# Expert results scattered to token order, output filled with x beforehand and finished by accumulating DMAs

## The chip, the cores and the metric

One Trainium2 chip, all 8 cores. Each core works on one of the 8 sequences with its own copy of the weights; nothing is exchanged. The metric is the device time of the slowest core, in microseconds (us).

## The reference, cut to what matters

For x of shape [8, 2048, 1024] in f32:

```python
xn = layernorm(x)                       # per token
# retention: 16 heads of 64, decay mask, no softmax; group norm over (time, head); then @ Wout
s  = attention(xn, Wq, Wk, Wv, gn_weight, gn_bias, Wout)
# mixture of experts: 16 experts, each token picks 4
combine = route(xn)                     # [T, 16], 4 weights per token, the rest 0
out = 0
for e in range(16):
    y_e = silu(xn @ w_gate[e].T) * (xn @ w_up[e].T) @ w_down[e].T
    out = out + combine[:, e:e+1] * y_e
return x + s * silu(out)
```

The last line is where this change lies: the sum of a token's four weighted expert results, its SiLU, the product with s, and the addition of x.

## The kernel before

All instructions of an engine are written out by hand, engine by engine, with semaphores between them. The order in each engine's program is the order of execution. The stages, for the 2048 tokens (16 tiles of 128) of a core:

1. Layer norm and the V projection; the normalised tokens go to memory as bf16 (`xnr`, `xn_d`).
2. Q and K projections and the attention, 32 iterations. In the gaps VectorE computes the routing (`rt_*`, called by `routing(i)`). It gives every token four slots in a table of 79 blocks of 128 places (`NB = 79`). Each block belongs to one expert, so blocks are padded. `rt_tokens` (i = 23) copies the table of token numbers `TOK` out of PSUM bank 7, where TensorE has put it together from one-hot products (`token_table`). `SLI` holds the slots of each token. Meanwhile GpSimd's queue converts the down weights from f32 to bf16 in memory (`convert`, L312).
3. The expert stage: 79 blocks in the order `ORDER`, which goes round five weight slots, each slot walking through its own run of blocks. For block i TensorE does the gate products (L557), up (L566), the transposes of the next block's tokens (L547), the down products of block i-1 (L590) and the transposes of h (L575). ScalarE and VectorE evict one half each of the result into `yb[i % 5]` (L1179, L1022). In the first four blocks the attention's output projection (L614) is done beside it.
   - GpSimd issues for each step i: `rows(i + 2)` (L303, an indirect gather of 128 token rows of 2 KB from `xn_d`, after the transposes of block i-4), the gather of gate and up weights of block i (L295, after the up products of the slot's former block) and the down weights of block i-1. A weight gather whose expert is the one already in the slot has all indices out of bounds and moves nothing. New experts come to all five slots at about the same time.
   - SP issues for each block, once both halves are evicted (`a_ye`, `v_ye`), the write of `yb` to the block's 128 rows of `y_d` (L276). Blocks 76 and 77 also let it load the first x tiles, the rest follow (L263).
   - An eviction into `yb[i % 5]` waits until the write of block i-5 has landed (`d_ys`).
4. The tail, 16 tiles of 128 tokens. When all results have landed and TensorE is through, GpSimd gathers for each tile four times 128 rows of 2 KB by `SLI` (L370), into one of four buffer sets. TensorE sums them with diagonal matrices of the weights (`z_sum`, L645), ScalarE takes SiLU (L1188), VectorE multiplies by s (L1071) and adds x (L1077), SP stores (L280). Four output buffers `of`.

## Time and profile before

| | |
|---|---|
| median of 3 runs | 991.8 us (991.42 to 994.88) |
| the profiled execution | 991.42 us |
| span of its slowest core (core 0) | 989.9 us |
| spans of the cores | 958.1 to 989.9 us |
| TensorE (PE) busy | 845.4 us, 85% |
| VectorE (DVE) busy | 383.4 us, 39% |
| ScalarE (ACT) busy | 348.8 us, 35% |
| GpSimd (POOL) busy | 323.5 us, 33% |
| software queue (GpSimd's DMAs) | 125.65 MB, 66.4% of 16 engines |
| hardware queue (SP's DMAs) | 60.06 MB, 17.5% of 16 engines |

A busy share is an average over four stages with different limits. The bytes of a DMA that converts f32 to bf16 are counted as written, so it reads twice as many. The rows that the prediction rests on stand in their own section below: slices of the span, waits, instructions in order of time, DMA queues and busy time by stretch.

### The profile page before, as it was taken

Reading aid. Unit: us, or ns where it says so; the run is one execution under the profiler, and the core shown is the slowest. Engines: PE = TensorE matmul, PEld = TensorE weight load, DVE = VectorE, ACT = ScalarE, POOL = GpSimd, SP = SyncE. Lnnn points to the kernel's source line nnn. Section 1 sums busy time; section 2 is a strip of 40 time slices with the busy share of each in tenths; the row PEclk is TensorE's granted clock in tenths of the full one; section 3 lists DMA queues with packets and bytes.
Section 4 is the critical chain, followed back from the end, with each engine's and each line's share of the span. In section 5 each row is a group of like instructions: output and inputs, shape, how many; then the busy total and the mean of one; then the engine's idle time right before and its main releaser. Section 6 shows DMA issues by size and latency. Waiting matters only on the chain.

```text
span 989.9 us, 16641 instructions; the slowest of 8 cores (958.1 to 989.9 us)
## 1 busy us (share of the span) xinstructions
PE 845.4 (85%) x5314; PEld 414.0 (42%) x5314; DVE 383.4 (39%) x848; ACT 348.8 (35%) x597; POOL 323.5 (33%) x348
## 2 busy tenths in 40 slices
PE   1789998999997899999968999979999959963444
PEld 1334354545554344455534555535555425531111
DVE  3324147878853343322212233322223213241543
ACT  1334345555565222333323333323333313320211
POOL 0000011020021321354434544534455415207773
PEclk9899999999997999999989999989999979995887
DMA  8999899999999997596999375995567983779996
GB/s 210 276 275 257 145 110 101 105 113 159 124 137 112 197 214 197 100 274 152 226 240 220 89 168 161 208 240 160 127 163 160 205 242 92 186 258 330 297 302 213
DMA packets 64226, 186.76 MB, mean 189 GB/s; under 512 B 23632, under 2 KB 24912, under 8 KB 57616
## 3 DMA queue, kind: packets, MB, share of 16 engines
q0 software_dynamic: 40384, 125.65, 66.4%
q1 hardware_dynamic: 23760, 60.06, 17.5%
q8 instruction: 47, 0.77, 0.3%
q14 instruction: 35, 0.29, 0.1%
HBM read 529.81 MB, written 50.07 MB: 586 GB/s over the span
## 4 chain that ended last, share of the span: by engine, by line
PE 61%; DMA 21%; DVE 6%; issue 5%; POOL 4%; ACT 1%; SPq 1%; DVEq 0%; POOLq 0%; ACTq 0%
DMA arena<-wgu,arena 13%; PE parena L557 11%; PE parena L566 11%; PE parena L590 11%; PE parena L614 6%; PE parena L425 4%; POOL arena L370 4%; PE parena L434 4%; PE parena L393 3%; DMA arena<-x 3%; PE parena L547 3%; DMA arena<-y,arena 2%; PE parena L401 2%; DMA arena<-xT 2%; DVE arena L664 2%
## 5 line engine op out<-in xcount | busy, mean ns | idle before, releaser
L557 PE MATMUL parena<-arena 128*128 128x512 bf16 x632 | 156.3, 392 | 31.1 <-DMA arena<-wgu,arena 29.4
L566 PE MATMUL parena<-arena 128*128 128x512 bf16 x632 | 152.3, 385 | 0.0
L590 PE MATMUL parena<-arena 128*128 128x512 bf16 x632 | 149.3, 379 | 2.3 <-DVE arena L1028 1.3
L1016 DVE TENSOR_TENSOR arena<-arena,parena 128x512 bf16<-128x512 f32 x79 | 54.4, 688 | 240.0 <-PE parena L566 236.9
L303 POOL DMA_INDIRECT arena<-xnr,arena x79 | 76.1, 963 | 195.6 <-PE parena L547 172.0
L1155 ACT COPY arena<-parena 128x1024 bf16<-128x1024 bf16 x79 | 79.9, 1011 | 122.1 <-PE parena L547 122.1
L295 POOL DMA_INDIRECT arena<-wgu,arena x79 | 78.5, 994 | 83.2 <-PE parena L566 47.5
L557 PEld LDWEIGHTS parena<-arena 128*128 128x128 bf16 x632 | 59.7, 100 | 93.4 <-issue 39.4
L1022 DVE CAST arena<-parena 128x512 bf16<-128x512 f32 x79 | 54.7, 692 | 111.5 <-PE parena L590 111.5
L1168 ACT ACTIVATE arena<-parena 128x512 f32<-128x512 f32 x79 | 47.2, 597 | 141.2 <-PE parena L557 141.2
L566 PEld LDWEIGHTS parena<-arena 128*128 128x128 bf16 x632 | 62.9, 100 | 77.6 <-issue 5.7
L295 POOL DMA_INDIRECT arena<-wdb,arena x78 | 77.2, 990 | 44.8 <-issue 21.3
L645 PE MATMUL parena<-arena 128*128 128x512 bf16 x128 | 43.2, 502 | 55.8 <-DMA arena<-y,arena 55.8
L370 POOL DMA_INDIRECT arena<-y,arena x64 | 67.6, 1057 | 50.0 <-DMA y<-arena 30.8
L590 PEld LDWEIGHTS parena<-arena 128*128 128x128 bf16 x632 | 58.4, 98 | 59.0 <-issue 2.8
L312 POOL DMA_DIRECT2D wdb<-wd x32 | 16.8, 525 | 174.2 <-DMA wdb<-wd 174.2
L1179 ACT CAST arena<-parena 128x512 bf16<-128x512 f32 x79 | 46.2, 585 | 61.9 <-PE parena L590 61.9
L393 PE MATMUL parena<-arena 128*128 128x512 bf16 x256 | 60.6, 392 | 5.3 <-DMA arena<-wv 5.3
L425 PE MATMUL parena<-arena 128*128 128x512 bf16 x256 | 63.3, 392 | 0.0
L614 PE MATMUL parena<-arena 128*128 128x512 bf16 x256 | 57.6, 387 | 3.9 <-DVE arena L1002 3.9
L434 PE MATMUL parena<-arena 128*128 128x512 bf16 x256 | 60.8, 380 | 0.0
L547 PEld LDWEIGHTS parena<-arena 128*128 128x128 bf16 x632 | 42.2, 98 | 18.6 <-issue 0.2
(121 smaller groups left out, 881.0 us busy)
## 6 DMA issues: line engine op xcount, KB each, us to landing
y<-arena SPq DMA_DIRECT2D x79, 256.0 KB, 7.8
arena<-x SPq DMA_DIRECT2D x32, 512.0 KB, 14.3
wdb<-wd POOLq DMA_DIRECT2D x32, 512.0 KB
arena<-xT SPq DMA_DIRECT2D x8, 1024.0 KB, 17.8
out<-arena SPq DMA_DIRECT2D x16, 512.0 KB, 4.8
arena<-wqk POOLq DMA_DIRECT2D x8, 512.0 KB, 11.4
xnr<-arena SPq DMA_DIRECT2D x16, 256.0 KB, 13.3
arena<-wv POOLq DMA_DIRECT2D x2, 1024.0 KB, 14.0
```

What stands on the lines that cost most here:

```text
L295: gpsimd.indirect_dma_start(out=dst, out_offset=None, in_=src, in_offset=bass.IndirectOffsetOnAxis(ap=IDX[:, col:col + 1], axis=0), bounds ...
L303: gpsimd.indirect_dma_start(out=xrow[i % NX], out_offset=None, in_=xn_d, in_offset=bass.IndirectOffsetOnAxis(ap=TOK[:, b:b + 1], axis=0)). ...
L370: gpsimd.indirect_dma_start(out=yg[t % 4][j], out_offset=None, in_=y_d, in_offset=bass.IndirectOffsetOnAxis(ap=SLI[:, t * 4 + j:t * 4 + j ...
L393: mm = tensor.matmul(bank(2 + h), xnT[k][:, t * 128:(t + 1) * 128], wv[:, h * 4096 + k * 512:h * 4096 + (k + 1) * 512], start=(k == 0), st ...
L425: mm = tensor.matmul(bank(0), wqk[hp][:, k * 256:k * 256 + 128], xnT[k][:, g * 512:(g + 1) * 512], start=(k == 0), stop=(k == NK - 1))
L434: mm = tensor.matmul(bank(1), wqk[hp][:, k * 256 + 128:(k + 1) * 256], xnT[k][:, g * 512:(g + 1) * 512], start=(k == 0), stop=(k == NK - 1))
L547: mm = tensor.transpose(bankb(5, 128, k * 128), xrow[i % NX][:, k * 128:(k + 1) * 128], identb)
L557: mm = tensor.matmul(bank(0), xb[i % 2][:, k * 128:(k + 1) * 128], wg[s][:, k * 512:(k + 1) * 512], start=(k == 0), stop=(k == NK - 1))
L566: mm = tensor.matmul(bank(1), xb[i % 2][:, k * 128:(k + 1) * 128], wu[s][:, k * 512:(k + 1) * 512], start=(k == 0), stop=(k == NK - 1))
L590: mm = tensor.matmul(bank(3 + h), ht[i % 2][:, q * 128:(q + 1) * 128], wd[s][:, q * 1024 + h * 512:q * 1024 + (h + 1) * 512], start=(q == ...
L614: mm = tensor.matmul(bank(p + h), oT[k][:, t * 128:(t + 1) * 128], wout[:, k * 1024 + h * 512:k * 1024 + (h + 1) * 512], start=(k == 0), s ...
L1155: scalar.copy(xb[i % 2], bankb(5)).then_inc(a_xb, 1)
```

## The change

The results are scattered to where their tokens want them, so that the tail can load plain tiles.

- `y_d` becomes [4 x 2048, 1024]: row j x 2048 + token holds the token's j-th result. Its view `y4_d` has for each token the four rows, 4 MiB apart.
- `token_table` keeps the products of the four choices j apart in PSUM (four regions of 80 columns instead of one). `rt_tokens` sums them to `TOK` and computes the target rows `DST` as well. Token numbers are stored with 1 added, so that a place without a token can be told: it gets an index out of bounds in both tables.
- The gather of token rows gets a bounds check, so places without a token move nothing.
- SP no longer writes results. GpSimd does, by an indirect DMA, six steps behind (`results(i - 6)`).
- SP copies x to the output, memory to memory, one tile of 512 KB each time that four more blocks are through; the tail's loads of x are gone.
- In the tail SP loads for each tile [128, 4, 1024] in one DMA. VectorE only multiplies. GpSimd adds the product onto the output in memory by an accumulating DMA.

```diff
-    y_d = nc.dram_tensor("y", [NB * 128, D], BF16, kind="Internal").ap()
+    y_d = nc.dram_tensor("y", [4 * L, D], BF16, kind="Internal").ap()
+    y4_d = y_d.rearrange("(j l) d -> l j d", j=4)
...
@@ sync
-            for i in range(NB):
...
-                sync.wait_ge(a_ye, i + 1)
-                sync.wait_ge(v_ye, i + 1)
-                sync.dma_start(out=y_d[b * 128:(b + 1) * 128, :], in_=yb[i % NY]).then_inc(d_ys[i % NY], 16)
-            load_xf(8, NT)
+            def load_y(t):
+                sync.dma_start(out=yt[t % 4], in_=y4_d[t * 128:(t + 1) * 128]).then_inc(d_yg[t % 4], 16)
+
             for t in range(NT):
-                sync.wait_ge(v_f, t + 1)
-                sync.dma_start(out=out_d[t * 128:(t + 1) * 128, :], in_=of[t % 4]).then_inc(d_out[t % 4], 16)
+                sync.wait_ge(t_y, 8 + 4 * t)
+                sync.dma_start(out=out_d[t * 128:(t + 1) * 128, :],
+                               in_=x_d[t * 128:(t + 1) * 128, :]).then_inc(d_xo, 16)
+            sync.wait_ge(t_y, NB)
+            for q in range(NY):
+                sync.wait_ge(d_ys[q], 16 * ((NB - q + NY - 1) // NY))
+            for t in range(4):
+                load_y(t)
+            for t in range(NT):
+                if t + 4 < NT:
+                    sync.wait_ge(t_z, t + 1)
+                    load_y(t + 4)
...
@@ gpsimd
+            def results(i):
+                s, r = ORDER[i]
+                b = PER * s + r
+                gpsimd.wait_ge(a_ye, i + 1)
+                gpsimd.wait_ge(v_ye, i + 1)
+                gpsimd.indirect_dma_start(
+                    out=y_d, out_offset=bass.IndirectOffsetOnAxis(ap=DST[:, b:b + 1], axis=0),
+                    in_=yb[i % NY], in_offset=None,
+                    bounds_check=lim_y, oob_is_err=False).then_inc(d_ys[i % NY], 16)
...
+            gpsimd.wait_ge(v_dst, 1)
             convert(24, 32)
...
                 if i >= 5:
                     down_weights(i - 1)
+                if i >= 6:
+                    results(i - 6)
             down_weights(NB - 1)
...
+            for i in range(NB - 6, NB):
+                results(i)
+            gpsimd.wait_ge(d_xo, 16 * NT)
             for t in range(NT):
...
+                gpsimd.wait_ge(v_f, t + 1)
+                gpsimd.dma_start(out=out_d[t * 128:(t + 1) * 128, :], in_=of[t % 4],
+                                 accum_op=ALU.add).then_inc(d_out[t % 4], 16)
...
@@ vector, rt_tokens
-                vector.tensor_copy(TOK, bank(7, 80)).then_inc(v_tok, 1)
+                tj = bank(7, 320).rearrange("p (j b) -> p j b", b=80)
+                own(vector.reduce_sum(EB, bank(7, 320).rearrange("p (j b) -> p b j", b=80), axis=AX.X))
+                own(vector.scalar_tensor_tensor(out=JV.rearrange("p (j b) -> p j b", b=80), in0=tj, scalar=0.5,
+                                                in1=base4[:, :, None].broadcast_to([128, 4, 80]),
+                                                op0=ALU.is_gt, op1=ALU.mult))
+                done()
+                ts(PADV, EB, 0.5, ALU.is_lt, 20000.0, ALU.mult)
+                done()
+                own(vector.scalar_tensor_tensor(out=EB, in0=EB, scalar=-1.0, in1=PADV, op0=ALU.add, op1=ALU.add))
+                done()
+                vector.tensor_copy(TOK, EB).then_inc(v_tok, 1)
+                own(vector.reduce_sum(EQ, JV.rearrange("p (j b) -> p b j", b=80), axis=AX.X))
+                done()
+                ts(EQ, EQ, -2048.0, ALU.mult, 6144.0, ALU.add)
+                done()
+                tt(EB, EB, EQ, ALU.add)
+                done()
+                vector.tensor_copy(DST, EB).then_inc(v_dst, 1)
...
@@ vector, tail
-                vector.tensor_tensor(t1[t % 2].rearrange("p (k l) -> p k l", l=128), st[t],
-                                     sz[t % 2].rearrange("p (k l) -> p k l", l=128), op=ALU.mult).then_inc(v_t1, 1)
-                vector.wait_ge(v_t1, t + 1)
-                vector.wait_ge(d_xf[t], 16)
                 if t >= 4:
                     vector.wait_ge(d_out[t % 4], 16 * (t // 4))
-                vector.tensor_tensor(of[t % 4], t1[t % 2], xf[t], op=ALU.add).then_inc(v_f, 1)
+                vector.tensor_tensor(of[t % 4].rearrange("p (k l) -> p k l", l=128), st[t],
+                                     sz[t % 2].rearrange("p (k l) -> p k l", l=128), op=ALU.mult).then_inc(v_f, 1)
```

## Rows read from the trace of the kernel before

**Rows 1.** The page's 40 slices: TensorE and DMA, busy share in tenths.

```profile
PE   1789998999997899999968999979999959963444
...
DMA  8999899999999997596999375995567983779996
```

**Rows 2.** Waits: engine, line, releaser; us in total, times, longest, from 330 us on.

```profile
POOL arena L303 <- PE parena L547: 172.0, 63, 11.6
...
PE parena L645 <- DMA arena<-y,arena: 55.8, 14, 19.8
...
POOL arena L370 <- DMA y<-arena: 30.8, 1, 30.8
PE parena L557 <- DMA arena<-wgu,arena: 29.4, 8, 9.0
```

**Rows 3.** Instructions in order of time, the tail: start us, duration us, instruction, idle before.

```profile
882.01 1.89 PE L590 MATMUL parena<-arena 128*128 128x512 bf16 x8 [1.33 <-DVE arena L1028]
...
884.07 0.69 DVE L1022 CAST arena<-parena 128x512 bf16<-128x512 f32 x1 [1.12 <-PE parena L590]
...
890.02 0.96 POOL L370 DMA_INDIRECT arena<-y,arena  x1 [30.78 <-DMA y<-arena]
...
903.73 3.57 PE L645 MATMUL parena<-arena 128*128 128x512 bf16 x8 [19.84 <-DMA arena<-y,arena]
...
979.59 3.27 PE L645 MATMUL parena<-arena 128*128 128x512 bf16 x8 [3.70 <-DMA arena<-y,arena]
...
985.67 1.23 DVE L1077 TENSOR_TENSOR arena<-arena 128x1024 f32<-128x1024 f32 x1 [0.24 <-DVE arena L1071]
```

**Rows 4.** The tensor y: its gathers, and the landing of all its DMAs.

```profile
L370 POOL DMA_INDIRECT arena<-y,arena x64: 942/946/1818, 890.0 to 975.0; - x64
...
DMA to landing us min/median/max: 2.0/5.9/19.4
```

**Rows 5.** DMA queues from 890 to 990 us, and the output's issues (KB each, us to landing).

```profile
q0 software_dynamic: 5120, 16.78, 55.2%
q1 hardware_dynamic: 3241, 11.77, 30.9%
...
out<-arena SPq DMA_DIRECT2D x16, 512.0 KB, 4.8
```

**Rows 6.** Busy time by stretch in the tail; the last three numbers: clock, DMA share, GB/s.

```profile
890.00:895.00 5.00, 0.00 (x0) 0.00 (x0) 0.00 (x0) 0.00 (x0) 3.81 (x4) 0.50 1.00 388
...
890.00:990.00 100.00, 43.16 (x128) 14.32 (x128) 38.88 (x32) 16.37 (x16) 67.65 (x64) 0.72 0.86 286
```

**Rows 7.** DMA queues from 120 to 210 us: packets, MB, share of 16 engines.

```profile
q0 software_dynamic: 2461, 8.97, 91.8%
```

**Rows 8.** GpSimd's instructions in order of time, two steps of the expert stage.

```profile
477.30 0.96 POOL L303 DMA_INDIRECT arena<-xnr,arena  x1 [2.30 <-PE parena L547]
...
483.15 0.96 POOL L303 DMA_INDIRECT arena<-xnr,arena  x1 [2.30 <-PE parena L547]
...
485.71 0.99 POOL L295 DMA_INDIRECT arena<-wdb,arena  x1 [0.30 <-issue]
```

**Rows 9.** The gathers of token rows (L303).

```profile
DMA to landing us min/median/max: 3.3/10.6/35.3
```

**Rows 10.** Busy time by stretch in the expert stage, columns as in rows 6.

```profile
480.00:545.00 65.00, 54.18 (x324) 27.35 (x322) 15.40 (x27) 19.75 (x27) 26.29 (x27) 0.95 1.00 230
...
780.00:815.00 35.00, 22.09 (x124) 10.69 (x123) 5.51 (x10) 6.90 (x11) 8.99 (x10) 0.85 0.93 244
545.00:600.00 55.00, 55.00 (x338) 28.19 (x337) 17.03 (x37) 20.34 (x28) 26.71 (x29) 1.00 0.57 153
```

**Rows 11.** VectorE's groups from 255 to 300 us: busy us, mean ns, idle before.

```profile
L738 DVE SCALAR_TENSOR_TENSOR arena<-arena,parena 128x64 f32<-128x64 f32 x34 | 7.5, 221 | 8.0 <-PE parena L487 5.1
...
L664 DVE TENSOR_TENSOR arena<-arena 128x320 f16<-128x320 bf16 x3 | 1.5, 484 | 0.0
```

**Rows 12.** GpSimd in order of time, the conversions behind the row gathers.

```profile
289.03 0.52 POOL L312 DMA_DIRECT2D wdb<-wd  x1 [11.03 <-DMA wdb<-wd]
```

More of the change, by code:

```diff
@@ L119, in build_program @@
         BIG = af(OT + 4096, 1280)
+        PADV, JV = af(OT + 6144, 80), af(OT + 6224, 320)
         EB, EQ = af(OT + 6912, 80), af(OT + 6992, 80)
@@ L144, in build_program @@
         dg = [ab((14336 if i < 32 else 24576 - 2048) + i * 64, 64) for i in range(64)]
-        xf = [af(26624 + i * 1024, 1024) for i in range(4)]
-        xf += [af(36864 + i * 1024, 1024) for i in range(6)]
-        xf += [af(VV + i * 1024, 1024) for i in range(6)]
-        yg = [[ab(XNT + i * 2048 + j * 512, 512) for j in range(4)] for i in range(4)]
+        yt = [ab(XNT + i * 2048, 2048).rearrange("p (j d) -> p j d", j=4) for i in range(4)]
         sz = [af(43008 + i * 1024, 1024) for i in range(2)]
-        t1 = [af(45056 + i * 1024, 1024) for i in range(2)]
         of = [af(30720 + i * 1024, 1024) for i in range(4)]
@@ L176, in build_program @@
         o += 608
-        TOK = af(o, 80).bitcast(U32)
-        o += 80
+        TOK, DST = af(o, 80).bitcast(U32), af(o + 80, 80).bitcast(U32)
+        o += 160
         SUMS, SQS, ST16 = af(o, 32), af(o + 32, 32), af(o + 64, 16)
@@ L181, in build_program @@
         gshift = af(o + 128, 8)
+        assert o + 136 <= ARENA_W
         ident, ustr, blk = cst[:, 0:128], cst[:, 128:256], cst[:, 256:384]
@@ L200, in build_program @@
         d_yg = [sem(f"d_yg{i}") for i in range(4)]
-        d_xf = [sem(f"d_xf{i}") for i in range(NT)]
+        d_xo = sem("d_xo")
         d_cv = [sem(f"d_cv{i}") for i in range(2)]
@@ L304, in rows @@
                     out=xrow[i % NX], out_offset=None, in_=xn_d,
-                    in_offset=bass.IndirectOffsetOnAxis(ap=TOK[:, b:b + 1], axis=0)).then_inc(d_xr[i % NX], 16)
+                    in_offset=bass.IndirectOffsetOnAxis(ap=TOK[:, b:b + 1], axis=0),
+                    bounds_check=lim, oob_is_err=False).then_inc(d_xr[i % NX], 16)
+            lim_y = gpsimd.to_reg(4 * L - 1)
+            def results(i):
[7 more added lines that the diff above has]
+                    bounds_check=lim_y, oob_is_err=False).then_inc(d_ys[i % NY], 16)
             def convert(lo, hi):
@@ L360, in _ @@
                     down_weights(i - 1)
+                if i >= 6:
+                    results(i - 6)
             down_weights(NB - 1)
-            gpsimd.wait_ge(v_sl, 1)
-            for q in range(NY):
-                gpsimd.wait_ge(d_ys[q], 16 * ((NB - q + NY - 1) // NY))
-            gpsimd.wait_ge(t_y, NB)
+            for i in range(NB - 6, NB):
+                results(i)
+            gpsimd.wait_ge(d_xo, 16 * NT)
             for t in range(NT):
-                if t >= 4:
-                    gpsimd.wait_ge(t_z, t - 3)
-                for j in range(4):
-                    gpsimd.indirect_dma_start(
-                        out=yg[t % 4][j], out_offset=None, in_=y_d,
-                        in_offset=bass.IndirectOffsetOnAxis(ap=SLI[:, t * 4 + j:t * 4 + j + 1], axis=0)
-                    ).then_inc(d_yg[t % 4], 16)
+                gpsimd.wait_ge(v_f, t + 1)
+                gpsimd.dma_start(out=out_d[t * 128:(t + 1) * 128, :], in_=of[t % 4],
+                                 accum_op=ALU.add).then_inc(d_out[t % 4], 16)
         @block.tensor
@@ L514, in token_table @@
                 for j in range(4):
-                    mm = tensor.matmul(bank(7, 80), oha[c % 2][:, j * 128:(j + 1) * 128],
+                    mm = tensor.matmul(bank(7, 80, j * 80), oha[c % 2][:, j * 128:(j + 1) * 128],
                                        ohb[c % 2][:, j * 80:(j + 1) * 80],
-                                       start=(c == 0 and j == 0), stop=(c == NT - 1 and j == 3))
+                                       start=(c == 0 and j == 0), stop=(c == NT - 1 and j == 3),
+                                       skip_group_check=True)
                 mm.then_inc(t_tok, 1)
```

27 lines of the change are left out of this document (7 added, 20 removed).

## The prediction

> **What bounds the kernel now.** I read the page's slices first [rows 1]: TensorE's digit is 9 nearly everywhere and falls to 3 or 4 in the last four slices, where the DMA engines stay at 9. So there are two regimes. Up to 884 us TensorE is the bound. The last 106 us (the tail, which gathers the four expert results of each token, sums them on TensorE and writes the output) have another one.
>
> The waits [rows 2] name it: TensorE waits 55.8 us for the gathers of y, and GpSimd 30.8 us before the first of them. The order of time [rows 3] gives the steps of the tail: last down product until 883.9, its eviction until 884.8, its write to y, the first gather at 890.0, first sum at 903.7, last sum 979.6 to 982.9, then SiLU, multiply, the add from 985.7 and the store: 989.9. Between 890.0 and 975.0 GpSimd issues 64 gathers [rows 4], 1.35 us each with the gap behind it (85.0 / 63). That is 5.4 us for each of 16 tiles, so instruction issue on GpSimd sets the pace. The DMA engines have little room beside it: 28.58 MB in 100 us, at a share of 0.86 [rows 5, 6], with 388 GB/s in a 5 us stretch [rows 6].
>
> **The tail, part by part.**
>
> Removed: 64 gathers, 16 loads of x (8.4 MB, most of them beside the first gathers) and 16 adds on VectorE (the last from 985.7, some 1.2 us, off the path but for the last). The issue bound of 85 us goes. What is late next is the DMA work itself, and its price is the question.
>
> Start. The last result now leaves by a scatter from GpSimd, with the 0.96 us of an indirect DMA [rows 3] where SP's plain write took about 0.3. The rest of the 5.3 us from the eviction to the first gather stays: first load of y at 890.7, against 890.0 [rows 3]. Nothing won here. But 1 MB in one load, without x beside it, lands in some 5 us, where four gathers took until 903.7; that is inside the sum below.
>
> Loads of y: 16 of 1.05 MB. The SP queue moved 11.77 MB for 30.9% of the 16 engines' 100 us, which is 381 GB/s; the gathers moved 16.78 MB for 55.2%, 304 GB/s [rows 5]. These loads go by the SP queue with the same 2 KB pieces, so between 2.75 and 3.45 us each. I take 2.75: queue and issue are the SP queue's, and one request has 512 pieces. 16 x 2.75 = 44.0 us.
>
> Accumulating stores: 16 of 0.52 MB, each reads 0.52 MB from SBUF and 0.52 MB from memory and writes 0.52 MB. The trace has no such operation. Lower bound: a plain store at 381 GB/s, 1.38 us. Upper bound: the copy from memory to memory with a cast, wdb<-wd, which also reads 1.05 MB and writes 0.52: 8.97 MB written for 91.8% of 90 us [rows 7], 109 GB/s, 4.83 us each. I take 2.75 us, the two read streams at the SP queue's rate. It lies nearer to the store's row: the half that comes from SBUF is what the store does, and the kernel lets only two conversions fly at a time. About 12 of the 16 fall before the last load of y has landed (each is issued some 7 us, or a tile and a half, behind its load, and takes a tile to land): 12 x 2.75 = 33.0 us. At the bounds 16.6 and 58.0.
>
> End, after the last load: sum 3.3, SiLU 1.2, multiply 1.3, issue 0.8, landing 4.8 as the present store plus 1.4 for the second stream: 12.8 us [rows 3, 5]. Sum: 890.7 + 2 us to first landing (the least of any DMA on y, [rows 4]) + 44.0 + 33.0 + 12.8 = 982.5, against 989.9: the tail wins 7.4 us. TensorE is covered: 16 sums at the 3.57 us of the low clock are 57 us beside 77. The four output buffers are as well: four accumulates at 5.5 us a tile give each 22 us.
>
> The Trainium skill (DMA: Bandwidth & Descriptors, Where 436 GB/s comes from) holds that transfers to and from memory are bound at about 358 GB/s for each core. By it, 33.6 MB of memory traffic (16.8 of y, 16.8 read and written by the accumulates) would take 94 us. The trace passes it for a short time, 388 GB/s [rows 6]. What it would do here is rival 3.
>
> **The expert stage.**
>
> GpSimd's fourth DMA. A block takes 5.85 us on TensorE. GpSimd now issues three DMAs for each, the first at 477.30 and again at 483.15, which shows the 5.85, and the third at 485.71; ahead of the first it waits 2.3 us for the transposes of a later block [rows 8]; 172 us of such waits in all [rows 2]. The scatter costs 0.96 + 0.3 us like the other indirect ones; its result is evicted 0.7 us after the down product [rows 3], about when the third is issued. So it takes 1.3 of the 2.3 us and 1.0 us is left. If that cover went (a scatter over 2.3 us), every block would be late by the difference, 79 times: the price is in the rivals. The eviction of block i-1 waits for the scatter of block i-6, issued five blocks or some 27 us ahead. Landing of the row gathers on this queue has a median of 10.6 and a maximum of 35.3 us [rows 9]; the long ones are where weights are in front, and there TensorE is stopped by the same weights. I take nothing for it; from zero to a few us. SP loses its 79 writes, which nobody waits for.
>
> DMA traffic. When the slots change experts the engines are full: a share of 1.00 in the first and 0.93 in the last of three stretches, 150 us together, against 0.57 in between [rows 10], and TensorE's 29.4 us of waits for gate and up weights lie there [rows 2]. What comes on top there delays it one for one. Added: a copy of 0.52 MB every four blocks (every 23.4 us), 6 in these stretches, between 1.38 and 4.83 us each by the bounds above: 8 to 29 us. Removed: padding. 79 blocks hold 10,112 places, 8,192 are used, and the gather of rows and the result's write now skip the other 19%; for the 20 blocks of these stretches ((150 - 29.4) / 5.85) 2 x 20 x 0.262 MB x 0.19 = 2.0 MB, at the 230 GB/s of [rows 10] 9 us. Net -1 to +20; I take +2, a copy at 1.9 us, since it has no cast and half the conversion's reads. The other 10 copies lie where there is room.
>
> Routing: VectorE gets eight instructions more, three over 320 elements (0.48 us each) and five over 80 (0.22 us, as those over 64), 2.5 us, with the waits between them some 3.7 [rows 11]. Its 8.0 us of idle time before the state updates alone, in the nine steps of that stretch [rows 11], take it up within a few steps: 0 to 3.7, I take 0.5. GpSimd's row gathers come 1.6 us later, but the conversions behind them wait 11.0 us for their predecessors anyway [rows 12].
>
> **Sum.** 989.9 - 7.4 + 2 + 0.5 = 985.0 for the span. The profiled execution has 991.4 for a span of 989.9, so 1.5 lies around it, and its time stands 0.4 below the median of 991.8: 986.5, which I give as 986, 0.6% faster.
>
> **Rivals.**
> 1. The accumulate costs a plain store. For it: the same queue bytes toward memory. Against: it has to read what it adds to. 890.7 + 2 + 44 + 16.6 + 11.4 = 964.7, with the experts' 2.5 and 1.5: 969.
> 2. The accumulate costs what the conversion did, 4.83 us, and is the new bound of the tail. For it: the only row with 1.05 MB read for 0.52 written into memory. Against: a cast and two in flight. 890.7 + 2 + 44 + 58 + 14.9 = 1009.6; copies by the same measure add 6 rather than 2; 1017. It decides the sign from 3.4 us for each accumulate on.
> 3. Memory itself binds, and 5 MB more pass through it than now (33.6 against 28.6). The mean of 286 GB/s at a share of 0.86 makes 332 at full share; midway to the 388 of one stretch [rows 6] is 360: 93 us. 890.7 + 2 + 93 + 5 = 991, with 2.5 and 1.5: 995, no change. For it: eight cores are in their tails together. Against: the 388.
> 4. GpSimd fails as cover in the expert stage: a scatter with its gap takes 2.5 us, which decides from 2.3 on. 0.2 us x 79 = 16 us: 1002. For it: a scatter is in no row. Against: each indirect DMA of [rows 8] has 0.96 or 0.99 us.
> 5. Each token's four results now lie 4 MiB apart and meet in the same part of memory. At the slow rate of [rows 7], 109 GB/s, a tile takes 9.6 us: 890.7 + 2 + 154 + 13 = 1060, with 2.5 and 1.5: 1064. Against: neighbouring tokens lie 2 KB apart, and 16 engines work on them at once. The Trainium skill (DMA: Bandwidth & Descriptors, Latency and other measured facts) reports 103 GB/s where the rows of neighbouring partitions are 4 MiB apart; no row here shows such a pitch.
>
> **Chances.** Forecast 0.36, rivals 1 to 5: 0.25, 0.22, 0.08, 0.06, 0.03. About 0.5% is what a measurement of this kernel can tell from no change. The forecast's own spread (975 to 997, from the 3.45 us load and the copies) puts 0.23 of its 0.36 in faster, 0.12 in same, 0.01 in slower. Faster 0.23 + 0.25 = 0.48; same 0.12 + 0.08 = 0.20; slower the rest, 0.32. The range from 963 to 1018 leaves out rival 5, part of rival 2 and the edges of rival 1.
>
> **What would show it.** First load of y near 891 and first sum before 898, against 890.0 and 903.7; tiles of the tail 5.5 us apart (4.1 under rival 1, 7.6 under rival 2); the accumulates' share of the software queue, over its megabytes, gives their price directly; in the expert stage GpSimd's wait for transposes down from 172 to some 90 us, and waits for weights within a few us of 29. Wrong if the time of the tail leaves 90 to 102 us, or if the last down product ends more than 5 us away from 883.9.

## The result, and the profile after

The changed kernel takes 1038.3 us (median of 12 executions, 1023.3 to 1109.7), the kernel before 995.7 us on the same chip (12 executions, 991.4 to 1106.9). Some executions of either lie far above the rest, most of them with a lower granted clock on some cores (0.79 to 0.81 on cores 4 to 7 in the one of 1109.7 us) and two, of 1074.0 and 1074.3 us, without a lower clock on the cores that were slowest; all ratios, here and below, leave such executions out, and where too few are left only times are given. The ratio is 1.035, 95% interval 1.031 to 1.040. The change makes the kernel 3.5% slower, against 0.6% faster in the forecast, and outside the range of 963 to 1018.

First the spans of four cores in the profiled execution, which took 1025.5 us:

```profile
core 0: 1000.9 us, clock 0.919
...
core 3: 994.9 us, clock 0.934
...
core 5: 1023.9 us, clock 0.940
...
core 7: 1021.2 us, clock 0.945
```

Before, core 0 was the slowest with 989.9, and core 5 had 965.2. Core 0 lost 11 us, core 5 lost 59. So two things have to be found: what only cores 4 to 7 pay, and why the tail is shorter on hardly any core, where some 7 us were forecast. For each core I split the span at the end of the last down product (core 0's in [rows 3]), and took the median distance of two down products as the block:

```
us                         core 0  1      2      3      4      5      6      7
last down product before   883.9   863.0  851.7  871.7  869.6  851.0  864.1  870.9
last down product after    882.0   871.7  865.8  878.4  890.4  910.3  889.2  906.2
tail before                106.0   103.4  106.4  105.1  112.3  114.2  109.9  113.5
tail after                 118.9   112.5  115.3  116.4  112.7  113.6  112.5  115.0
block after (before 5.85)  5.85    5.85   5.85   5.85   6.05   6.69   5.85   6.60
```

The tail is longer by 9 to 13 us on cores 0 to 3, and within 3 us of before on cores 4 to 7.

**Cores 4 to 7: a signal that comes late.** The waits of core 5 from 330 us on (engine, line, releaser; us in total, times, longest) have a line that the kernel before hardly had:

```profile
POOL arena L298 <- PE parena L554: 98.4, 54, 3.7
PE parena L564 <- ACT arena L1174: 18.0, 27, 0.8
```

The gate product waits for ScalarE's eviction of the transposes. What delays that eviction is seen in the order of time (start us, duration us, instruction, idle before), first on core 5, then on core 0:

```profile
644.04 1.89 PE L564 MATMUL parena<-arena 128*128 128x512 bf16 x8 [0.72 <-issue]
...
647.11 1.03 POOL L310 DMA_INDIRECT y<-arena  x1 [0.27 <-issue]
647.49 0.61 PE L554 MATMUL parena<-arena 128*128 128x128 bf16 x8
...
649.36 1.01 ACT L1174 COPY arena<-parena 128x1024 bf16<-128x1024 bf16 x1 [2.69 <-PE parena L554]
...
649.97 1.03 POOL L298 DMA_INDIRECT arena<-xnr,arena  x1 [1.83 <-PE parena L554]
...
650.73 1.89 PE L564 MATMUL parena<-arena 128*128 128x512 bf16 x8 [0.68 <-ACT arena L1174]
...
653.80 1.02 POOL L310 DMA_INDIRECT y<-arena  x1 [0.27 <-issue]
```

```profile
641.68 1.03 POOL L310 DMA_INDIRECT y<-arena  x1 [0.30 <-issue]
642.22 0.61 PE L554 MATMUL parena<-arena 128*128 128x128 bf16 x8
...
642.97 1.01 ACT L1174 COPY arena<-parena 128x1024 bf16<-128x1024 bf16 x1 [1.57 <-PE parena L554]
643.58 1.03 POOL L298 DMA_INDIRECT arena<-xnr,arena  x1 [0.87 <-PE parena L554]
```

On core 0 the eviction starts 0.75 us behind the start of the transposes (642.22 to 642.97), on core 5 1.87 us (647.49 to 649.36). TensorE did its work at the same pace; it is the semaphore update that ScalarE, and GpSimd with its row gather, see 1.1 us later. The eviction then ends behind the down product that covered it, and the next gate product starts 6.69 us after the last one (644.04 to 650.73). Counted over 77 blocks, the eviction started more than 1.0 us behind the transposes 53 times on core 5, 52 on core 7, 37 on cores 4 and 6, and once on cores 0 and 2. In the kernel before the median of this lag is 0.76 us on every core. How long the signal is held varies: the median lag is 1.85 us on core 5, 1.6 on core 7 and 0.9 to 1.0 on cores 4 and 6.

**The tail.** Core 0, from the last down product to the last store:

```profile
880.09 1.89 PE L597 MATMUL parena<-arena 128*128 128x512 bf16 x8 [1.41 <-DVE arena L1052]
882.12 0.59 ACT L1198 CAST arena<-parena 128x512 bf16<-128x512 f32 x1 [2.93 <-PE parena L597]
...
885.84 80.95 SPq L261 DMA_DIRECT2D arena<-y  x16
893.14 4.91 PE L652 MATMUL parena<-arena 128*128 128x512 bf16 x16 [11.17 <-DMA arena<-y]
...
986.76 3.57 PE L652 MATMUL parena<-arena 128*128 128x512 bf16 x8 [3.08 <-DMA arena<-y]
...
993.45 0.86 POOL L378 DMA_DIRECT2D out<-arena  x1 [5.81 <-DVE arena L1095]
```

The first sum starts at 893.1, 10.6 us earlier than before [rows 3], the last at 986.8, 7.2 us later. The DMA queues of core 0 from 900 to 1000 us (packets, MB, share of 16 engines), and the output's issues (KB each, us to landing), say why:

```profile
q1 hardware_dynamic: 6637, 13.17, 48.6%
q0 software_dynamic: 2304, 8.39, 44.4%
...
out<-arena POOLq DMA_DIRECT2D x16, 512.0 KB, 9.8
```

q0 holds the 16 accumulating stores: 44.4 us / 16 = 2.78 us each. q1 holds the loads of y: 48.6 us for 13.17 MB are 3.87 us per tile of 1.05 MB. Busy times of 80 us of it, with the columns of [rows 6]:

```profile
900.00:980.00 80.00, 39.51 (x96) 11.64 (x96) 13.97 (x12) 12.10 (x12) 10.56 (x13) 0.56 0.99 237
```

The DMA engines are busy for 0.99 of the time at 237 GB/s, where the tail before had 0.86 and 286 GB/s [rows 6]. (What an accumulate reads of the output is not in these GB/s.) The DMA work sets the pace, 2.78 + 3.87 = 6.65 us of it for each tile. From the first sum to the last it is 6.24 us a tile, as the last accumulates follow behind the last sum. A full share does not say what the engines wait for, and a load of y does not cost the same everywhere. Here are stretches with loads of y alone, before a core's first accumulate, on cores 2, 3, 4 and 5 in turn:

```profile
872.00:882.00 10.00, 6.20 (x16) 2.31 (x18) 1.23 (x1) 1.02 (x1) 0.00 (x0) 0.52 1.05 384
885.00:895.00 10.00, 5.10 (x12) 1.61 (x13) 1.04 (x1) 1.02 (x1) 0.00 (x0) 0.50 1.01 299
897.00:906.00 9.00, 5.56 (x16) 2.24 (x18) 0.99 (x1) 1.02 (x1) 0.00 (x0) 0.58 1.04 385
917.00:927.00 10.00, 3.89 (x10) 1.26 (x11) 1.22 (x1) 1.02 (x1) 0.00 (x0) 0.62 1.00 259
```

Cores 2 and 4 are the first of the pairs 2/3 and 4/5 to reach the tail (their loads start at 869.6 and 894.3, those of cores 3 and 5 at 882.3 and 914.2). The first of a pair loads at 384 GB/s, the second, beside a neighbour already in its tail, at 260 to 300. Pairs 0/1 and 6/7 show the same, 386 and 381 GB/s against 319 and 266. It goes with the order and not with the core: in experiment 7 core 0 is ahead of core 1, and has 377 against 294.

### The profile page after: what moved, and what is told of

It reads as the page before. It is cut to its first block, busy times and chain, and to the rows that moved or that the text cites. A ratio compares the mean times of both kernels' runs of the same rounds, so it can differ in the third digit from the quotient of the medians.

```text
span 1023.9 us, 16561 instructions; the slowest of 8 cores (981.1 to 1023.9 us)
## 1 busy us (share of the span) xinstructions
PE 856.4 (84%) x5314; PEld 414.2 (40%) x5314; DVE 367.9 (36%) x840; ACT 343.0 (33%) x597; POOL 356.8 (35%) x379
## 4 chain that ended last, share of the span: by engine, by line
PE 60%; DMA 10%; DVE 7%; issue 6%; another core or an unknown queue 6%; ACT 5%; SPq 4%; DVEq 0%; ACTq 0%; POOLq 0%
PE parena L564 13%; PE parena L573 12%; DMA arena<-y 8%; PE parena L597 7%; PE parena L554 6%; PE parena L621 6%; PE parena L431 4%; PE parena L399 3%; ACT arena L1174 3%; PE parena L440 3%; PE parena L407 2%; DMA arena<-xT 2%; DVE arena L671 2%; DVE arena L729 2%
## 5 line engine op out<-in xcount | busy, mean ns | idle before, releaser
L298 POOL DMA_INDIRECT arena<-xnr,arena x79 | 81.0, 1025 | 127.7 <-PE parena L554 98.4
L564 PEld LDWEIGHTS parena<-arena 128*128 128x128 bf16 x632 | 58.8, 100 | 94.2 <-issue 39.7
L310 POOL DMA_INDIRECT y<-arena x79 | 80.8, 1023 | 41.0 <-DVE arena L1046 21.0
L573 PEld LDWEIGHTS parena<-arena 128*128 128x128 bf16 x632 | 62.6, 99 | 76.6 <-issue 4.0
L597 PEld LDWEIGHTS parena<-arena 128*128 128x128 bf16 x632 | 58.3, 98 | 59.5 <-issue 3.2
L652 PEld LDWEIGHTS parena<-arena 128*128 128x128 bf16 x128 | 14.7, 123 | 87.7 <-issue 83.2
```

What stands on the lines that cost most here:

```text
L298: gpsimd.indirect_dma_start(out=xrow[i % NX], out_offset=None, in_=xn_d, in_offset=bass.IndirectOffsetOnAxis(ap=TOK[:, b:b + 1], axis=0), ...
L310: gpsimd.indirect_dma_start(out=y_d, out_offset=bass.IndirectOffsetOnAxis(ap=DST[:, b:b + 1], axis=0), in_=yb[i % NY], in_offset=None, bou ...
L564: mm = tensor.matmul(bank(0), xb[i % 2][:, k * 128:(k + 1) * 128], wg[s][:, k * 512:(k + 1) * 512], start=(k == 0), stop=(k == NK - 1))
L573: mm = tensor.matmul(bank(1), xb[i % 2][:, k * 128:(k + 1) * 128], wu[s][:, k * 512:(k + 1) * 512], start=(k == 0), stop=(k == NK - 1))
L597: mm = tensor.matmul(bank(3 + h), ht[i % 2][:, q * 128:(q + 1) * 128], wd[s][:, q * 1024 + h * 512:q * 1024 + (h + 1) * 512], start=(q == ...
```

## The experiments

All were timed beside the kernel before on the same chip, in four groups on four chips. On the chip of the first group the late signals fell on cores 4 to 7, as above, on the chips of the other three on cores 0 to 3. "The disturbed half" is meant below.

**What of the expert stage is needed for the late signal?** Three theories went into the first group: the scatter as an indirect write (A), four DMAs per block being too many for GpSimd (B), the copies of x (C).

1. The scatter replaced by a plain DMA, in place and queue the same:

```
-  gpsimd.indirect_dma_start(out=y_d, out_offset=DST[:, b], in_=yb[i % NY], ...)
+  gpsimd.dma_start(out=y_d[b * 128:(b + 1) * 128, :], in_=yb[i % NY])
```

> The changed kernel, but GpSimd writes each result by a plain DMA into its block's 128 rows instead of an indirect one to token rows (the tail then sums rows of wrong tokens; padding is written too, 20.7 MB instead of 16.8). Theory A (the scatter as an indirect write delays TensorE's semaphore updates on cores 4 to 7, so their blocks take 6.7 us instead of 5.85): the blocks go back to 5.85 us on all cores, last down product of cores 5 and 7 before 880 us instead of 907 to 912, time about 1003, set by the tail of core 0. Rival B (four DMAs per block are too many for GpSimd's queue): cores 5 and 7 stay above 1018. Rival C (the copies of x to the output disturb the cores): the same, above 1018.

Ratio 1.009 (1.004 to 1.014). All cores have blocks of 5.85 us, core 5's last down product ends at 855.1 (851.0 before, 910.3 changed), core 7's at 876.8. Core 5 in order of time:

```profile
649.02 0.60 POOL L310 DMA_DIRECT2D y<-arena  x1
649.92 0.61 PE L551 MATMUL parena<-arena 128*128 128x128 bf16 x8
...
650.68 1.01 ACT L1171 COPY arena<-parena 128x1024 bf16<-128x1024 bf16 x1 [1.57 <-PE parena L551]
```

0.76 us again. There still are four DMAs in each block and the copies: B and C fall, A stands.

2. Results written by SP as before, the copies kept:

```
+  sync.dma_start(out=y_d[b * 128:(b + 1) * 128, :], in_=yb[i % NY])
-  gpsimd: results(i - 6)
```

> The changed kernel, but SP writes each result into its block's rows as before the change, with the copies of x between these writes (the tail sums rows of wrong tokens). Theory A: blocks of 5.85 us on all cores, about 1003 us. Rival B: the same, since GpSimd is back at three DMAs per block; A and B are told apart by the kernel with the plain DMA from GpSimd. Rival C: cores 5 and 7 stay above 1018 us.

Ratio 1.016 (1.007 to 1.025), blocks of 5.85 us everywhere; the last down product of core 0 at 895.9, of core 5 at 866.0. Without the scatter nothing is late, but the rest of the change, copies and accumulates, still loses 1 to 2%.

3. The scatter moved up in GpSimd's group, behind the row gather:

```
   rows(i + 2)
+  results(i - 7)
   ...
-  results(i - 6)
```

> The changed kernel with the scatter moved in GpSimd's order: results(i-7) right behind rows(i+2) instead of results(i-6) behind the down weights; nothing else. Theory A: the 1.5 us after the scatter's start now hold the update of the gate products, for which VectorE and ScalarE have slack until the up products end, so the blocks of cores 4 to 7 go back to 5.85 us and the time to about 1003. Rivals B and C: nothing changes, about 1025 to 1035.

Ratio 1.030 (1.021 to 1.038), blocks of 6.58 and 6.69 us on cores 5 and 7. The signal is now late behind the down weights' gather, the last of the group. My theory of a window right behind the scatter fell.

4. Scatter and plain tiles, but x loaded, added and stored as before (no copies, no accumulate):

```
-  out <- x copies, accum_op=ALU.add
+  load_xf(...), tensor_tensor(of, t1, xf, add), sync store
```

> Only the first half of the change: results scattered to token order and plain tiles in the tail, but x loaded in the tail, added by VectorE and the output stored by SP as before the change (the x loads of tiles 8 to 15 one at a time between the tail's other transfers). Theory A: cores 5 and 7 end their experts at 905 to 912 us as in the changed kernel; tail by packets' time (2.7 us a tile for y, 1.4 for x, 1.4 for the store) some 98 us against 110 to 115; about 1010. Rival C: without the copies their experts end before 880, about 985. Rival B: as theory A.

1010.2 to 1066.3 us. The disturbed half has blocks of 6.06 to 7.40 us: the late signals do not need the copies (rival C). Whether they are worse without them is not shown. The profile is of an execution of 1058.1 us, in which cores 4 and 5 span 1038.2 and 1056.5; in the one of 1010.2 us they span 974.9 and 998.0, while cores 6 and 7 agree within 2 us and the clock is 0.94 to 0.96 in both. So the price of the late signals differs between executions of one kernel, by some 60 us on a core, and why is open. Cores 0 to 3 have no late signals and show what this half of the change brings where nothing is held: last down product at 868.3, 860.0, 843.7, 863.8 and tails of 97 to 100 us, spans 10 to 22 us shorter than before.

5. The scatter in every second block only (the tail then loads other data of the same size, in contiguous rows):

```
+  if i % 2: gpsimd.dma_start(out=y2_d[b * 128:(b + 1) * 128, :], in_=yb[i % NY])
+  else:     the scatter
```

> The changed kernel with every second block's results written by a plain GpSimd DMA to a tensor of its own, and the scatter kept for the other blocks; the tail loads other finite data of the same size, so the output is not the reference's. It asks whether the late signal of the transposes on cores 5 and 7 belongs to each single scatter. If each scatter delays the signals of its own block or the next one, half the blocks stand at 6.6 us and half at 5.85, the mean is about 6.2, and the last down product of core 5 comes near 880 (851 before, 910 changed). If it is a state of the whole core or die that the scatters bring about, nearly all blocks are at 6.5 or above and it stays near 905 to 910. If it needs a certain density of scatters, all blocks are at 5.85 and it is near 855.

1030.3 us (1025.7 to 1106.9). Core 3, one block of each kind:

```profile
780.06 0.61 POOL L312 DMA_DIRECT2D y<-arena  x1
780.72 0.61 PE L558 MATMUL parena<-arena 128*128 128x128 bf16 x8
...
781.47 1.01 ACT L1178 COPY arena<-parena 128x1024 bf16<-128x1024 bf16 x1 [1.57 <-PE parena L558]
...
785.94 1.02 POOL L314 DMA_INDIRECT y<-arena  x1 [0.27 <-issue]
786.57 0.61 PE L558 MATMUL parena<-arena 128*128 128x128 bf16 x8
...
788.23 1.01 ACT L1178 COPY arena<-parena 128x1024 bf16<-128x1024 bf16 x1 [2.48 <-PE parena L558]
```

Lag 0.75 us behind the plain write and 1.66 behind the scatter, and so on in turn: its blocks go 6.7, 5.6, 6.7, 5.6. Each scatter disturbs its own block; it is no state of the core. The undisturbed core 5 has 5.85 throughout.

6. The empty places of a block scattered too, to rows of their own, so that nothing is skipped:

```
-  y_d: 4 * L rows; padding index out of bounds
+  y_d: 4 * L + NB * 128 rows; padding index = 4 * L + 128 * b + p
```

> The changed kernel with the empty places of a block scattered too, each to a row of its own behind the 8192 result rows, so that the scatter skips nothing. It asks whether the skipping of out-of-range rows is what holds back the signals. If skipping is the cause: blocks of 5.85 us on all eight cores. If any indirect write does it: on four cores (those of one half, cores 4 to 7 on the first chip, 0 to 3 on the second) median blocks of 6.3 to 6.7 us as in the changed kernel, the other half 5.85, plus 0 to 5 us of traffic for the padding rows.

Ratio 1.043 (1.033 to 1.053), cores 0 to 3 at 6.16, 6.62, 6.30 and 6.69 us. Skipping is not the cause.

7. The scatter's indices set to the block's own consecutive rows:

```
-  DST = token's row
+  DST = 128 * b + p
```

> The changed kernel with the scatter's indices set to the block's own 128 consecutive rows: the same indirect write, but nothing is skipped and the rows lie side by side, as in the plain store; the tail then reads rows in block order, so the output is not the reference's. It asks whether the form of the instruction or the addresses hold the signals back. If the form (an indirect write at all): one half of the chip keeps blocks of 6.2 us and more, its last down products come 40 us or more later than those of the other half. If the scattered rows: blocks of 5.85 us and no late transposes' signal on all cores, time below 1010.

Ratio 1.058 (1.051 to 1.065), blocks of 6.22, 6.69, 5.93 and 6.61 us on cores 0 to 3. The same bytes to the same rows as in experiment 1, whose blocks were undisturbed: it is the indirect form of the write, not where it goes.

8. Only 32 rows of each block scattered:

```
-  ap=DST[:, b:b + 1], in_=yb[i % NY]
+  ap=DST[0:32, b:b + 1], in_=yb[i % NY][0:32]
```

> The changed kernel with only the first 32 rows of each block scattered, the tail loading other finite data of the same size, so the output is not the reference's. It asks whether the hold grows with the rows written. Dose by rows: the hold behind the scatter's issue shrinks from 2.2 us to 1.3 or less, the transposes' signal comes on time and the blocks of all cores are 5.85 us. Dose by instruction: the hold stays 2.1 to 2.2 us and the disturbed half keeps blocks of 6.5 us and more.

1036.6 and 1068.1 us; in the second, which was profiled, the blocks of cores 0 to 3 are 6.88, 7.15, 6.35 and 6.65 us. In the first, core 1 still spans 1035.0. A quarter of the rows disturbs about as much: the price is for the instruction, not for its bytes.

In experiments 5 and 8 the tail loads contiguous rows in place of four rows 4 MiB apart. The loads alone show the same two levels: in experiment 8 core 0, the first of its pair, has 426 GB/s and core 1 has 306. The pitch of 4 MiB is not what makes the loads slow.

**Can it be dodged?**

9. The rows of core 5 above gave a closed account of the block, and this was put to the test before experiments 7 and 8 ran: the row gather starts 0.61 us behind the eviction's start (649.36 to 649.97), the scatter 3.83 us later (653.80), and the next signal is let go 2.25 us behind the scatter (as 647.11 to 649.36): 6.69 us, the measured block. The late signal starts the next group, whose scatter makes the next signal late. Then a later start of the group should free the signal.

```
   gpsimd.wait_ge(t_xt, i + 3 - NX)
+  gpsimd.wait_ge(t_y, i + 1 - NX)
   rows(i + 2)
```

> The changed kernel with one wait more: GpSimd's group of four DMAs (rows, gate and up weights, down weights, scatter) starts behind the down product that follows the transposes, some 1.9 us later than now. Theory H: the group starts 0.6 us behind the transposes' signal, its scatter is issued 3.8 us later, and signals are held until 2.2 us behind that; 0.6 + 3.8 + 2.2 = 6.6 us is then the block, since the next transposes' signal falls into the hold each time and starts the next group. Shifted by 1.9 us, the hold ends about 0.8 us behind the next down product, whose readers have time, so the transposes' signal is free: blocks back to 5.85 to 5.95 us on all cores, last down product of the disturbed half 35 to 55 us earlier, time 998 to 1010. Rival I: the hold follows whatever is on the way, and another signal (gate, up or the turn of h) is late instead: blocks of 6.3 us or more in the disturbed half, time above 1018. By both the undisturbed half stays within 5 us.

1069.0 us (1054.6 to 1106.0), the last down products of cores 0 to 3 at 924.6 to 935.2: worse. The median block is back at 5.85 us or close to it, as the account wanted, but other blocks take 10.

10. The same wait in the kernel of experiment 4:

> The kernel with results scattered to token order and one plain load per tile, but x loaded and added on VectorE and stored by SP as before the change (no copies, no accumulating DMA), now with GpSimd's group of four started behind the down product. Theory H: blocks of 5.85 to 5.95 us on all cores, so that every core gets what the undisturbed half showed without the wait (last down product 8 to 15 us earlier than before, tail 97 to 100 us): longest span 965 to 978, ratio to the kernel before 0.970 to 0.985. Rival I: one half keeps blocks above 6.2 us and the time is 1000 or more, ratio above 1.005.

1041.7 us (1032.4 to 1104.9); cores 0 to 3 1010.8 to 1032.9, cores 4 to 7 946.0 to 956.0. Core 3 in one of its long blocks shows what happens:

```profile
758.46 1.89 PE L573 MATMUL parena<-arena 128*128 128x512 bf16 x8
760.19 1.89 PE L582 MATMUL parena<-arena 128*128 128x512 bf16 x8
761.92 0.61 PE L563 MATMUL parena<-arena 128*128 128x128 bf16 x8
...
763.20 1.02 POOL L322 DMA_INDIRECT y<-arena  x1 [0.27 <-issue]
...
766.20 0.60 ACT L1201 ACTIVATE arena<-parena 128x512 f32<-128x512 f32 x1 [6.85 <-remote]
766.69 1.01 ACT L1188 COPY arena<-parena 128x1024 bf16<-128x1024 bf16 x1
766.97 0.69 DVE L1049 TENSOR_TENSOR arena<-arena,parena 128x512 bf16<-128x512 f32 x1 [4.04 <-ACT arena L1201]
```

Gate product, up product and transposes are done by 760.4, 762.1 and 762.5, and their three readers on ScalarE and VectorE all start between 766.2 and 767.0. Their semaphore updates stand in the trace at 766.06, 766.15 and 766.24: they were held, by 5.7, 4.1 and 3.7 us, and let go together. Two groups had run without a pause ahead of it (scatters issued at 758.03 and 763.20, 5.2 us apart). So more than the transposes' signal is held, and the hold grows when groups follow each other closely. The account of 6.69 us described the changed kernel and did not tell what happens elsewhere; rival I, the hold follows whatever is on the way, is what was seen.

**The tail and the copies.**

11. The accumulating store replaced by a plain one (the output lacks x):

```
-  gpsimd.dma_start(out=out_d[...], in_=of[t % 4], accum_op=ALU.add)
+  gpsimd.dma_start(out=out_d[...], in_=of[t % 4])
```

> The changed kernel with its last product stored by a plain GpSimd DMA in place of the accumulating one (the output lacks x). It asks what of the tail of 118.9 us on core 0 is the accumulate. Theory D (the accumulating DMA's packets of 327 ns share the sixteen DMA engines with the y loads, and hold the tile pace at 6.6 us): with packets of some 159 ns a tile costs 2.7 us of load and 1.3 us of store, 4.0 to 4.4 us, so the sixteen tiles lose 16 x 2.2 = 35 us and the tail is 82 to 88 us on every core; cores 0 to 3 span 947 to 970. Rival (the loads themselves are slow, 4 pieces of 2 KB out of four regions): the y loads stay at 3.9 us and the pace is 5 us or more, tail 100 us or more. Cores 5 and 7 keep their blocks of 6.6 us and last down product near 906 to 910, so the time of the slowest core is 990 to 1000.

Ratio 1.013 (1.008 to 1.018): the blocks of the disturbed half (5.94 to 6.67 us) keep it slow. The tails are 86 to 96 us. The queues of core 4 from 875 to 955 us:

```profile
q1 hardware_dynamic: 8399, 16.68, 66.7%
q0 software_dynamic: 2304, 8.39, 27.9%
```

A plain store takes 0.279 x 80 / 16 = 1.40 us, a load of y 0.667 x 80 / 15.9 = 3.36 us. Against 2.78 and 3.87 the accumulate costs 1.4 us itself and 0.5 us in the load beside it, 1.9 us for each of 16 tiles: 30 us by these two cores. Over all cores the tails are 25 us shorter on the mean (114.6 against 89.9), so the 0.5 is less elsewhere.

The neighbour shows again. Core 3 of this run, whose neighbour, core 2, ends at 994.3, from 950 to 990 and from 997 to 1017 us:

```profile
q1 hardware_dynamic: 4907, 9.75, 78.7%
...
q1 hardware_dynamic: 2054, 4.06, 53.3%
```

A load of y takes 0.787 x 40 / 9.30 = 3.39 us while core 2 is in its tail and 0.533 x 20 / 3.87 = 2.75 us afterwards.

12. No copies of x (the output lacks x):

```
-  sync.dma_start(out=out_d[t * 128:(t + 1) * 128, :], in_=x_d[...])
```

> The changed kernel without the sixteen copies of x into the output; the accumulate stays, so the output lacks x. Theory E (the copies, 16 packets of 32 KB and some 1.55 us each, hold the DMA engines against the weights of the experts): the last down product on cores 0 to 3 comes 12 to 25 us earlier than in the changed kernel (882.0, 871.7, 865.8, 878.4), as the kernel with the results placed by token and no copies showed. Rival (the copies are hidden): the last down product moves by less than 4 us. The tail keeps 112 to 119 us by both. Die 1: blocks of 6.6 us or more on cores 5 and 7 by both, since the copies are not their cause.

1031.7 to 1052.2 us. Cores 6 and 7 (undisturbed in both) end the last down product at 846.0 and 851.3, in experiment 11 with the copies at 862.6 and 866.8: 16 us. The pair of experiments 3 and 4 gives 19, 14, 23 and 18 us on cores 0 to 3 of one chip (887.0, 873.6, 866.8, 881.7 against 868.3, 860.0, 843.7, 863.8). The copies are not hidden. The tail stays at 114 to 120 us.

**Is there a version that beats both?**

13. The kernel before with one part of the change, the row gather that skips the empty places:

```
   in_offset=bass.IndirectOffsetOnAxis(ap=TOK[:, b:b + 1], axis=0),
+  bounds_check=lim, oob_is_err=False)
```

> The kernel before with one part of the change alone: empty places of a block get a token number out of bounds, and the row gather skips them. Results, tail and x stay as they were. Theory F (the padding rows fetched by the 80 row gathers are useless DMA traffic: the experts' stage of the kernel that placed results by token without copies ended 8 to 24 us earlier on cores 0 to 3): the last down product comes 5 to 15 us earlier, the tail keeps 104 to 114 us, time 0.5 to 1.5% shorter than before. Rival G (the gain came from the results' scatter writing fewer rows and from SP no longer loading x there): less than 0.4% shorter. No core has blocks above 5.9 us by either theory, since no indirect write is there.

Ratio 0.994 (0.989 to 0.998), blocks of 5.85 us on all cores. Faster than before by little more than can be told from nothing.

14. The same with the last eight loads of x spread over the tail:

```
-  load_xf(8, NT)
   for t in range(NT):
+      if t + 8 < NT: load_xf(t + 8, t + 9)
```

> The kernel before with two things alone: the row gather skips the empty places of a block, and the last eight loads of x (4 MB) are not issued together ahead of the tail's gathers of results but one per tile, eight tiles ahead of its use. No scatter, no copies, no accumulating DMA. With the skip alone the ratio to the kernel before was 0.994 and the tail 105 to 118 us. Theory J: the 4 MB ahead of the first gathers delay the first sum by up to 4 MB / 240 GB/s = 17 us, of which the later tiles make good most, since the same bytes are moved in all; the kernel that placed results by token and spread x had tails of 97 to 102 us. Then the tail falls by 3 to 10 us against the kernel before and the ratio is 0.980 to 0.990. Rival K: the tail is bound by its bytes or by the 64 gathers of GpSimd whatever the order of x, and the ratio stays at 0.991 to 0.997.

Ratio 0.989 (0.983 to 0.994), 993.1 us against 1003.0 on that chip: it is ahead of both kernels. But the tails are 106 to 114 us, as before (103 to 114), so theory J's way to it is not shown, and the two intervals overlap. What can be said is that the skip, alone or with the spread loads, is worth 0.6 to 1.1%.

## Why the prediction was wrong, step by step

**The step that failed: GpSimd's fourth DMA in the expert stage.** "I take nothing for it; from zero to a few us." Its arithmetic of issue time held: the scatter takes 1.02 us with a gap of 0.27, and GpSimd's wait for the transposes fell from 172 us [rows 2] to 73.8 on core 0, where some 90 were forecast. On cores 0 to 3 the block stays at 5.85 us. What it missed is no matter of GpSimd's time: an indirect write makes semaphore updates of its core late. On core 5 the last down product went from 851.0 to 910.3, of which 4 remain with a plain write in its place (855.1), so about 55 us are the scatter's. Rival 4 had the right place and the right sign but another mechanism, a scatter of 2.5 us, and 16 us for it; its "for", that a scatter is in no row, was the true ground. An operation that no row shows was bounded by the duration of its relatives, and that bounds its own engine only.

**The second miss: the loads of y.** Term by term on core 0, forecast and measured:

```
first load of y                  890.7    885.8
least time to the first landing    2        2
16 loads of y                    44.0     61.9   (2.75 and 3.87 us each)
accumulates ahead of the end     33.0     36.1   (12 x 2.75; 13 x 2.78)
end                              12.8     14.1   (from the last sum on)
sum                              982.5    999.9  (span 1000.9)
```

The accumulate, the unknown of the forecast, came out as taken: 2.78 against 2.75 us, so rivals 1 (1.38) and 2 (4.83) fell. The load of y failed. 381 GB/s for the SP queue [rows 5] was read off loads of x and stores of the output, 512 KB each; no load of y was among them. The 2.75 us is what a load of y takes when the neighbour core is through (experiment 11), and for most of the tail it is not. Beside the neighbour's tail it took 3.39 us, which is the other bound of the forecast, the gathers' 3.45; with accumulates in place of the stores it took 3.87, beyond that bound. 1.12 us too little, 16 times, is 18 us, and the whole sum came out 17.4 us too short. (The 13 is worked back from the rows: 986.8 - 887.8 leaves 37 us beside the loads' 61.9, and 37 / 2.78 is 13. So that the sum closes proves nothing; 14 had been issued by 982.1, and each takes 9.8 us to land.) The start was better than forecast: the rest of the 5.3 us did not stay. The likely reason is that no load of x is in the way of the last write; no run separates it. It took 1.5 us from the eviction's start to the scatter and 2.2 from there to the first load (882.15, 883.60, 885.84).

Rival 3, memory as the bound, did not fall. It took 93 us for the tail's transfers, where the forecast's terms are 77 and the measured ones 61.9 + 36.1 = 98. Its ground, that all cores are in their tails together, is what the neighbour shows: a core without one in its tail loads y at 384 GB/s, with one at 260 to 320. Its number, 360 GB/s, is too high for that case. The Trainium skill (DMA: Bandwidth & Descriptors, Where 436 GB/s comes from) puts the memory's bound at about 358 GB/s for a core. The traces pass it on the core that is alone (384) and stay below it beside a neighbour. This is read from the traces; no run was made in which one core of a pair stays out of the tail, and which part the two cores share is not shown. Rival 5, the 4 MiB between a token's four rows, would have given 9.6 us for each tile: the 3.36 us of experiment 11 and the same levels with contiguous rows (behind experiment 8) are against it.

**DMA traffic: a small sum of two large terms.** "I take +2", between -1 and +20. On core 0 the stage came out 1.9 us shorter (883.9 to 882.0), on cores 1 to 3 longer by 8.7, 14.1 and 6.7. Both parts were larger than taken: the copies cost 14 to 23 us, while tokens in place of blocks won 15.6, 3.0, 8.0 and 7.9 us (experiment 4 against before). Waits for gate and up weights did come within a few us of 29 [rows 2], 26.4 on core 0. In which waits the copies' price lies was not separated.

**Which core is slowest.** All steps were made on core 0, which had 989.9. It has 1000.9 now, and by it alone the time would be 1002, slower by 1%, and within the range. Cores 5 and 7, 25 and 6 us shorter than core 0 before, set the time: nothing in the trace before sets them apart, and which half of the chip it is changed from chip to chip.

## What to carry to other kernels

Let no indirect write run from GpSimd beside a TensorE loop whose steps hang on fresh signals: with a plain write in its place 0.9% of the loss of 3.5% were left. When a change brings an operation that the trace doesn't show, bound what it does to others (signals, queues, all cores) as well as its own duration, and look at every core of the result before explaining the slowest. A queue's rate taken from a mixture of transfers is no price for one of them: an accumulating DMA costs twice a plain store, and a load can cost 2.75 us or 3.4 by what the neighbour core does at the time. Read such a price from a core whose neighbour is at the same work.

## What the runs showed of the hardware

- An indirect write of GpSimd holds back TensorE's semaphore updates on its core, the transposes' by 1.1 us in most blocks of core 5, and by 3.7 to 5.7 us in a block of experiment 10 when groups of DMAs follow each other closely, and lets them go together. It takes the indirect form: not the skipping, not scattered rows, not many rows (32 do about as much as 128), not four DMAs in a block; beside indirect reads alone (three in each block, before and in experiments 1 and 2) the median lag is 0.76 us on every core. Whether updates of other engines are held was not looked at.
- It does so on one half of the chip, cores 4 to 7 on the first chip of the experiments and cores 0 to 3 on three others, and by the spans in every execution of the changed kernel (core 5 never under 1021 us, 965 before). Why a half, what path the updates share with the write, and why the same kernel loses some 60 us more on a core in some executions (experiment 4) stays open. That the late signal stood behind the scatter (2.2 us) in the changed kernel but behind the last gather of the group in experiment 3 is not explained either.
- An accumulating DMA of 512 KB takes 2.78 us of the 16 engines, a plain store of the same bytes 1.40, and the loads beside it are slower, 3.87 against 3.36 us per 1 MB in pieces of 2 KB on the two cores compared.
- Cores 0/1, 2/3, 4/5 and 6/7 go together: a core's loads of 1 MB take 2.75 us when its neighbour is not in its tail and 3.39 when it is (core 3 of experiment 11), at a DMA share of 0.94 and 1.00; loads alone run at 384 GB/s or at 260 to 320.
- A copy of 512 KB within memory every 23.4 us costs 14 to 23 us over a stage of some 500 us; three stretches of that stage before the change have the DMA engines at 0.57 to 1.00 [rows 10].
